# A DeltaNet layer with a ternary FFN on eight cores: xq by blocks, weight loads moved, strips under the down projection

## The chip, the cores and the metric

One Trainium2 chip, all 8 cores, each with one sequence of 2048 tokens and the same weights. Nothing passes between the cores. The time is the device time of the slowest core in microseconds, median of the runs.

## The reference

The layer is an attention without softmax and an FFN with ternary weights, each followed by a residual sum and a layer norm (NH = 16 heads of D = 128, chunks of 64 tokens; FFN width 8192, model width 2048).

```
# attention, per head and chunk, state0 = 0, u = sigmoid(x Wb) * (x Wv)
att = where(tril, q @ k.T, 0)
o = att @ u + q @ state.T
state = state + u.T @ k
x = layernorm(x + concat(o) @ Wo)
# FFN
z = (x - mean) / sqrt(var + 1e-8)
s = 127 / max(abs(z)); xq = clip(round(s * z), -128, 127) / s
p = silu(xq @ sign(W_g).T) * (xq @ sign(W_u).T)
y = layernorm(x + p @ sign(W_d).T)
```

## The kernel before

The program is written out by hand: one instruction list for each engine, with semaphores between them, and three queues of transfers (SyncE's, ScalarE's, GpSimd's). The order of the instructions in the lists sets everything.

**Attention.** It runs in 16 steps m (four groups of heads by four blocks of 512 tokens). A step is 16 products of 16 matmuls: for w = 0 to 3 (q, k, beta, v) four banks j each (`proj`, L588 and L593). Product (w, j) waits for ScalarE's copy of product (w-1, j). ScalarE copies q, k and the sigmoid of beta (L476 to L480). The scan of step m-1 is laced in between. Weight blocks (4 MB each, cast from float32 to bfloat16 by the transfer) are loaded by GpSimd in four quarters (`load_w`, L238) into six slots; block i takes the slot of block i-6 and waits until that is used up. Step m uses blocks 4*(m//4) to 4*(m//4)+3. Token blocks come by `load_x` (L231) for the first four steps, later from a copy in memory.

**Signs of the FFN weights.** Beside the attention 76 of 192 strips (1 MB of float32 each) are turned to signs. ScalarE does it in `sign_strip` (L462), from two buffers, each refilled after its sign; in steps 1 to 14 after the copies of w = 0 to 2, by `strips_due`, two for each 4.4 products. Two strips make a unit, in one of two buffers `s8`. GpSimd's `unit` either stores it (`w8d`, L247: the last 4 of 12 units) or first makes four sums of it (L252 to L257) and stores those (`w8g`, L260: the first 8 of 12). ScalarE's first strip of unit n waits until unit n-2 is stored. On GpSimd units stand by the step and w in which they fall due; the weight loads of the next group stand in steps 3, 7, 11 and 15, one after the units of each w, and blocks 4 and 5 at the start, ahead of `load_x(2)`.

**Output projection and xq.** 16 blocks of 128 tokens (`out_proj`, L661). For each, VectorE adds the residual (L814), ScalarE normalises (L497), scales (L509) and rounds (L515), TensorE transposes (L676), and VectorE's `evac_xq` (L855) copies the block out: the first 8 blocks straight into the four xq tiles, the last 8 through two staging tiles `xqs`, from which SyncE's `store_xq` (L316) writes them to memory. An xq tile has 8 chunks of 512 tokens, so a block of 128 is a run of 128 in each chunk (256 bytes). SyncE also stores the normalised rows (`store_h`), loads the next rows (`load_xin`) and the first FFN weight triples.

**FFN.** Two passes over 1024 tokens with 8 stages each (qq = 0 to 15). A stage is 8 quads (gate and up in turn, `quad`) and a down projection of 32 products (`down`, L754: 8 blocks tb of 4). A quad is a 2x2 product with 7 multiplications instead of 8: 7 products of 8 matmuls (L729) on one triple `gu` of 0.9 MB, loaded by SyncE (`load_gu`) into a ring of three. The fourth product waits for ScalarE's copy of the first (`p1`, L540). ScalarE then makes the silu of the gate (L551). VectorE does the other sums, and under the down projection adds to eight float32 accumulators (L982), 1 MB each, which SyncE loads (`load_acc`) in quad 2 of stage 0, right behind the down weights (`load_wd`). SyncE's order in each quad: the triple three quads ahead, which waits for the quad whose slot it takes; in quad 2 also `load_wd`, which for pass 0 waits until the units are stored. The other 116 strips are signed by ScalarE in the quads from stage 0 on, two in each, until they are done. Pass 1 reads all signs back from memory.

The lines of the change are `gpsimd_program`, `sync_program`, `scalar_program`, the matmul in `tensor_program`'s `quad`, and `evac_xq` in `vector_program`.

Of the kernel before, what the change touches and what calls it, by code (L numbers as in the profile page):

```python
# [41 lines left out]
def build():  # L42
# [16 lines left out]
    sxq = dram("sxq", [4, 128, 8 * 512], F16)  # L59
# [6 lines left out]
    with stack:  # L66
# [28 lines left out]
        xqs = [at(f"xqs_{i}", 2048, F16, C0 + 28672 + i * 4096) for i in range(2)]  # L95
# [38 lines left out]
        s_xqs = [sem(f"xq_out{i}") for i in range(2)]  # L134
# [80 lines left out]

        def strips_due(m, i):

            return min(NSA, ((m - 1) * 12 + i + 1) * NSA // 166)
# [5 lines left out]
        def gpsimd_program(e):  # L224
# [44 lines left out]
            load_w(4)  # L269
            load_w(5)  # L270
            load_x(2)
            units = 0
            for m in range(1, NM):
                for w in range(4):
                    while units < strips_due(m, min(w * 4 + 3, 11)) // 2:
                        unit(units)
                        units += 1
                    if m % 4 == 3 and m + 3 + w < 20:
                        load_w(m + 3 + w)
                if m == 1:  # L280
                    load_x(3)
            for n in range(units, NUNIT):
                unit(n)


        def sync_program(e):
# [25 lines left out]
            def store_xq(b):  # L312
                e.wait_ge(v_tr, 2 * (b + 1))
                cs = slice((b % 4) * 128, (b % 4 + 1) * 128)
                for k in range(2):
                    e.dma_start(sxq[k * 2 + b // 4 - 2].rearrange("p (d s) -> p d s", d=8)[:, :, cs],  # L316
                                xqs[b % 2][:, k * 1024:(k + 1) * 1024].rearrange(
                                    "p (d s) -> p d s", d=8)).then_inc(s_xqs[b % 2], 16)
# [13 lines left out]
            def load_gu(n):  # L332
# [3 lines left out]
                elif n == NRING - 1:  # L336
                    for i in range(2):
                        e.wait_ge(s_xqs[i], 128)
# [51 lines left out]
            for b in range(NB):  # L390
# [11 lines left out]
                if b == 10:  # L402
                    load_gu(0)
                    load_gu(1)
            for b in (13, 14, 15):
                store_xq(b)
            load_gu(2)
            for ps in range(2):
                for q in range(NE):
                    qq = ps * NE + q  # L410
                    for i in range(8):
# [3 lines left out]
                        if i == 2:  # L415
                            load_wd(qq)
                            if qq == 0:
                                for tb in range(8):
                                    load_acc(0, tb)
# [10 lines left out]
                    if qq == NE - 1:  # L430
                        e.wait_ge(t_gu, 7 * 64)
                        for k in range(2):
# [9 lines left out]
        def scalar_program(e):  # L442
# [4 lines left out]
            def sign_strip(i):  # L447
# [15 lines left out]
                if i + 2 < NSTRIP and i + 2 != NSA and i + 2 != NSA + 1:  # L463
                    e.wait_ge(a_sg, i + 1)
                    load_strip(i + 2)

# [22 lines left out]
            for b in range(NB):  # L489
# [12 lines left out]
                             bias=stats[:, 89:90]).then_inc(a_sd2, 1)  # L502
                e.wait_ge(v_sc, b + 1)
# [30 lines left out]
            for qq in range(2 * NE):  # L534
                for i in range(8):
                    n, pair, is_u = qq * 8 + i, qq * 4 + i // 2, i % 2
                    e.wait_ge(t_gu, 7 * n + 1)
                    if n:
                        e.wait_ge(v_u2, n)
                    e.activation(p1_sb[:, :], ffn_bank(is_u, 0)[:, :], AF.Identity).then_inc(a_p1, 1)  # L540
# [3 lines left out]
                    if not is_u:  # L544
                        for k in range(4):
# [3 lines left out]
                            if qq and i == 0 and k == 0:  # L549
                                e.wait_ge(t_d, 32 * qq)  # L550
# [519 lines left out]
```

## Time and profile before

| what | value |
|---|---|
| median of 3 runs | 3861.61 us |
| lowest and highest run | 3854.06 and 4218.75 us |
| the profiled execution | 3865.07 us |
| its span, slowest core (core 6) | 3863.5 us |
| spans of the 8 cores | 3833.7 to 3863.5 us |
| TensorE busy | 3659.3 us (95%) |
| VectorE, ScalarE, GpSimd busy | 1594.7, 849.9, 614.4 us |

The profile is one execution, seen on its slowest core. Times in it are us from the start of the span. PE is TensorE, DVE VectorE, ACT ScalarE, POOL GpSimd and SP SyncE; L729 is line 729 of the kernel before. In a row `pr<-xq,gu` names what is written and what is read (buffer numbers left out); `x8` merges eight instructions; a bracket gives the idle time before the first and what ended it. A matmul's own time overlaps the next one's, so the pace of a stream is read from a merged row. "DMA to landing" is the time from issue until the data are there. The median takes in the one run far above the other two.

### The profile page before, as it was taken

The numbers are of one execution on the slowest core, as the hardware profiler recorded it, in microseconds if no ns is written. First come the engines' busy times: TensorE is split into PE (matmuls) and PEld (weight loads), VectorE is DVE, ScalarE is ACT, GpSimd is POOL, SyncE is SP. The second block draws the span as 40 slices with busy tenths as digits, with TensorE's granted clock in tenths as the row PEclk, the third lists the DMA queues.
The fourth block names the chain that finished last, engine by engine and source line by source line (L and its number), as shares of the span: only waits on it lengthen the run. The fifth ranks groups of instructions, "written<-read, shape, count | busy, mean of one in ns | idle before, by whom it ended". The sixth has DMA issues, their size and how long they took to land.

```text
span 3863.5 us, 48207 instructions; the slowest of 8 cores (3833.7 to 3863.5 us)
## 1 busy us (share of the span) xinstructions
PE 3659.3 (95%) x17888; PEld 1693.5 (44%) x17888; DVE 1594.7 (41%) x2408; ACT 849.9 (22%) x892; POOL 614.4 (16%) x454
## 2 busy tenths in 40 slices
PE   6998998989999759999999999999999999999998
PEld 2444444444444324444444444444444444444443
DVE  0121111111266524444444444457554454444546
ACT  0222232323144322322313223212110010010112
POOL 1350340431100130421405115000000000000000
PEclk9999999999999879999999999999999999999999
DMA  9988596595545682945639457343421121220212
GB/s 174 217 240 215 169 229 185 190 230 175 139 159 163 198 308 96 308 135 210 233 134 309 141 196 257 126 138 107 166 98 60 39 89 35 73 80 29 89 70 88
DMA packets 117443, 608.33 MB, mean 157 GB/s; under 512 B 29792, under 2 KB 29920, under 8 KB 81376
## 3 DMA queue, kind: packets, MB, share of 16 engines
q1 hardware_dynamic: 61632, 277.90, 21.8%
q10 hardware_dynamic: 27648, 201.34, 16.1%
q0 software_dynamic: 27936, 126.01, 13.3%
q8 instruction: 150, 2.46, 0.3%
q14 instruction: 77, 0.63, 0.1%
HBM read 525.66 MB, written 130.03 MB: 170 GB/s over the span
## 4 chain that ended last, share of the span: by engine, by line
PE 79%; DMA 13%; ACT 2%; POOL 1%; issue 1%; DVE 1%; another core or an unknown queue 1%; DVEq 0%; ACTq 0%; SPq 0%; POOLq 0%
PE pr L729 16%; PE pb L729 15%; PE pb L754 11%; PE pr L754 11%; PE pr L588 10%; PE pr L593 9%; DMA stripf<-wf 4%; DMA w8g<-s 4%; PE pr L661 4%; ACT s L462 2%; DMA w8d<-s 1%; DMA w<-wa 1%; DMA sh<-xin 1%; DMA sxq<-xqs 1%
## 5 line engine op out<-in xcount | busy, mean ns | idle before, releaser
L729 PE MATMUL pr<-xq,gu 128*128 128x512 f16 x2048 | 486.5, 386 | 82.9 <-DMA gu<-w8g 51.1
L593 PE MATMUL pr<-w,xt 128*128 128x512 bf16 x2048 | 459.6, 383 | 51.7 <-ACT u L480 51.7
L588 PE MATMUL pr<-xt,w 128*128 128x512 bf16 x2048 | 457.9, 382 | 36.0 <-DMA w<-wa 36.0
L729 PE MATMUL pb<-xq,gu 128*128 128x512 f16 x2048 | 476.0, 380 | 9.9 <-ACT p L540 8.5
L754 PE MATMUL pr<-wd,p 128*128 128x512 fp8e4 x2048 | 452.5, 379 | 0.0
L754 PE MATMUL pb<-wd,p 128*128 128x512 fp8e4 x2048 | 452.5, 379 | 0.0
L462 ACT ACTIVATE s<-stripf 128x2048 fp8e4<-128x2048 f32 x192 | 365.9, 1906 | 385.8 <-DMA stripf<-wf 190.5
L729 PE MATMUL pr<-sum_t,gu 128*128 128x512 f16 x1536 | 355.9, 382 | 0.0
L729 PE MATMUL pb<-sum_t,gu 128*128 128x512 f16 x1536 | 352.9, 379 | 0.3 <-DVE u L897 0.3
L729 PEld LDWEIGHTS pr<-xq,gu 128*128 128x128 fp8e4 x2048 | 201.9, 99 | 333.5 <-issue 100.0
L593 PEld LDWEIGHTS pr<-w,xt 128*128 128x128 bf16 x2048 | 199.5, 99 | 285.5 <-issue 62.7
L588 PEld LDWEIGHTS pr<-xt,w 128*128 128x128 bf16 x2048 | 199.0, 99 | 268.2 <-issue 44.4
L540 ACT ACTIVATE p<-pr 128x512 f32<-128x512 f32 x64 | 38.2, 597 | 1246.2 <-PE pr L729 1241.7
L729 PEld LDWEIGHTS pb<-xq,gu 128*128 128x128 fp8e4 x2048 | 199.8, 98 | 254.3 <-issue 16.8
L754 PEld LDWEIGHTS pr<-wd,p 128*128 128x128 bf16 x2048 | 200.5, 98 | 241.6
L754 PEld LDWEIGHTS pb<-wd,p 128*128 128x128 bf16 x2048 | 200.3, 98 | 241.7
L252 POOL TENSOR_TENSOR s<-s 128x1024 fp8e4<-128x1024 fp8e4 x64 | 127.9, 1998 | 1023.2 <-ACT s L462 1023.2
L982 DVE SCALAR_TENSOR_TENSOR acc<-pb,iscol,acc 128x512 f32<-128x512 f32 x256 | 191.0, 750 | 230.5 <-PE pb L754 230.5
L982 DVE SCALAR_TENSOR_TENSOR acc<-pr,iscol,acc 128x512 f32<-128x512 f32 x256 | 191.3, 750 | 221.6 <-PE pr L754 221.6
L551 ACT ACTIVATE p<-pr 128x512 bf16<-128x512 f32 x256 | 152.2, 597 | 480.9 <-DVE pr L877 460.6
L661 PE MATMUL pr<-w,ot 128*128 128x512 bf16 x1024 | 228.7, 384 | 11.2 <-DVE xin L814 11.2
L729 PEld LDWEIGHTS pr<-sum_t,gu 128*128 128x128 fp8e4 x1536 | 151.5, 99 | 185.3 <-issue 7.7
(80 smaller groups left out, 2563.9 us busy)
## 6 DMA issues: line engine op xcount, KB each, us to landing
stripf<-wf ACTq DMA_DIRECT2D x192, 1024.0 KB, 9.2
gu<-w8g SPq DMA_DIRECT2D x128, 896.0 KB, 6.3
w8g<-s POOLq DMA_DIRECT2D x64, 896.0 KB, 10.7
w<-wa POOLq DMA_DIRECT2D x80, 512.0 KB, 41.4
wd<-w8d SPq DMA_DIRECT2D x64, 512.0 KB, 8.7
xt<-sx SPq DMA_DIRECT2D x12, 2048.0 KB, 12.5
w8d<-s POOLq DMA_DIRECT2D x32, 512.0 KB, 9.3
xin<-x SPq DMA_DIRECT2D x16, 1024.0 KB, 6.2
```

Of the source, the lines that this page charges most:

```text
L252: e.tensor_tensor(s1, a21, a22, op=ALU.add, saturate=False).then_inc(g_s[0], 1)
L462: e.activation(out, src, AF.Sign, saturate=False).then_inc(a_sg, 1)
L540: e.activation(p1_sb[:, :], ffn_bank(is_u, 0)[:, :], AF.Identity).then_inc(a_p1, 1)
L551: e.activation(p_sb[:, fc * 1024 + th * 512:fc * 1024 + (th + 1) * 512], ffn_bank(0, k)[:, :], AF.Silu).then_inc(a_silu, 1)
L588: mm = e.matmul(pr[j][:, :], wbuf[blk % 6][:, j * 2048 + dc * 128:j * 2048 + (dc + 1) * 128], xt[par][:, dc * 512:(dc + 1) * 512], start=( ...
L593: mm = e.matmul(pr[j][:, :], xt[par][:, dc * 512 + j * 128:dc * 512 + (j + 1) * 128], wbuf[blk % 6][:, dc * 512:(dc + 1) * 512], start=(dc ...
L661: mm = e.matmul(pr[dg][:, :], ot[t % 2][:, fc * 512 + (b % 4) * 128:fc * 512 + (b % 4 + 1) * 128], wbuf[wo_slot(dg)][:, fc * 512:(fc + 1) ...
L729: mm = e.matmul(ffn_bank(is_u, k)[:, :], w[:, a * 1024 + d * 128:a * 1024 + (d + 1) * 128], x[:, d * 512:(d + 1) * 512], start=(d == 0 and ...
L754: mm = e.matmul(down_bank(tb, dg)[:, :], p_sb[:, kc * 1024 + tb * 128:kc * 1024 + (tb + 1) * 128], wd_w[dg][:, kc * 512:(kc + 1) * 512], s ...
L982: e.scalar_tensor_tensor(acc[tb][:, cs], down_bank(tb, dg)[:, :], iscol[:, ps * 8 + tb:ps * 8 + tb + 1], acc[tb][:, cs], op0=ALU.mult, op1 ...
```

## The change

It lays xq out in blocks of 128 tokens (8 chunks of 128 in a row), so that a block is one run of 1024 elements for VectorE's copy and the stores; the moving operand of a gate or up matmul is then four runs of 128. Two more staging tiles (in the space of `ot_0`, later `p`) hold blocks 12 to 15. On GpSimd the loads of blocks 4 and 5 move behind the units of step 1 and `load_x(3)`, and the loads of steps 3, 7, 11 each stand one w later, the last in the next step. On SyncE `load_gu(2)` moves ahead of the last three xq stores, and the accumulators of pass 0 are loaded one in each quad. On ScalarE the first `p1` copy moves ahead of the last block's scalings, and the strips of the FFN are signed 8 under each down projection from stage 0 and 9 in the quads of a stage from stage 1.

```diff
-        xqs = [at(f"xqs_{i}", 2048, F16, C0 + 28672 + i * 4096) for i in range(2)]
+        xqs = [at(f"xqs_{i}", 2048, F16, C0 + 28672 + i * 4096) for i in range(2)] + [
+            at(f"xqs_{i}", 2048, F16, B0 + i * 4096) for i in range(2, 4)]
...
+        def i_xqs(b):
+            return b % 2 + (2 if b >= 12 else 0)
...
             load_x(1)
-            load_w(4)
-            load_w(5)
             load_x(2)
...
                         unit(units)
                         units += 1
-                    if m % 4 == 3 and m + 3 + w < 20:
-                        load_w(m + 3 + w)
+                    if m % 4 == 3 and w and m + w + 2 < 20:
+                        load_w(m + w + 2)
+                    elif m % 4 == 0 and w == 0:
+                        load_w(m + 5)
                 if m == 1:
                     load_x(3)
+                    load_w(4)
+                    load_w(5)
...
                 for k in range(2):
-                    e.dma_start(sxq[k * 2 + b // 4 - 2].rearrange("p (d s) -> p d s", d=8)[:, :, cs],
-                                xqs[b % 2][:, k * 1024:(k + 1) * 1024].rearrange(
-                                    "p (d s) -> p d s", d=8)).then_inc(s_xqs[b % 2], 16)
+                    e.dma_start(sxq[k * 2 + b // 4 - 2][:, cs], xqs[i_xqs(b)][:, k * 1024:(k + 1) * 1024],
+                                ).then_inc(s_xqs[i_xqs(b)], 16)
...
                 elif n == NRING - 1:
                     for i in range(2):
-                        e.wait_ge(s_xqs[i], 128)
+                        e.wait_ge(s_xqs[i], 64)
...
+                if b == 15:
+                    load_gu(2)
             for b in (13, 14, 15):
                 store_xq(b)
-            load_gu(2)
...
                             load_wd(qq)
-                            if qq == 0:
-                                for tb in range(8):
-                                    load_acc(0, tb)
+                        if qq == 0:
+                            load_acc(0, i)
...
+            def copy_p1(n):
+                e.wait_ge(t_gu, 7 * n + 1)
+                if n:
+                    e.wait_ge(v_u2, n)
+                e.activation(p1_sb[:, :], ffn_bank(n % 2, 0)[:, :], AF.Identity).then_inc(a_p1, 1)
...
+                if b == NB - 1:
+                    copy_p1(0)
                 e.wait_ge(v_sc, b + 1)
...
+                            if n in (4, 6) and k == 0:
+                                e.wait_ge(s_xqs[n // 2], 64)
                             e.activation(p_sb[:, fc * 1024 + th * 512:fc * 1024 + (th + 1) * 512],
                                          ffn_bank(0, k)[:, :], AF.Silu).then_inc(a_silu, 1)
-                            if k in (0, 2) and strips < NSTRIP:
+                            if qq and k == 0 and strips < NSTRIP:
                                 sign_strip(strips)
                                 strips += 1
                     else:
-                        for k in range(2):
-                            if strips < NSTRIP:
+                        for k in range(2 if i == 7 else 1):
+                            if qq and strips < NSTRIP:
                                 sign_strip(strips)
                                 strips += 1
...
+                for tb in range(8):
+                    if strips < NSTRIP:
+                        e.wait_ge(t_d, qq * 32 + tb * 4 + 1)
+                        sign_strip(strips)
+                        strips += 1
...
-                                      x[:, d * 512:(d + 1) * 512],
+                                      x[:, :].rearrange("p (b c) -> p b c", b=4)[
+                                          :, :, d * 128:(d + 1) * 128],
...
-                    if b >= 10:
-                        e.wait_ge(s_xqs[b % 2], 32 * (b // 2 - 4))
+                    if b in (10, 11, 14, 15):
+                        e.wait_ge(s_xqs[i_xqs(b)], 32)
                     e.tensor_copy(dst, src).then_inc(v_tr, 1)
```

## Rows read from the trace of the kernel before

**Rows 1.** The page: span; busy time of each engine.

```profile
span 3863.5 us, 48207 instructions; the slowest of 8 cores (3833.7 to 3863.5 us)
...
PE 3659.3 (95%) x17888; PEld 1693.5 (44%) x17888; DVE 1594.7 (41%) x2408; ACT 849.9 (22%) x892; POOL 614.4 (16%) x454
```

**Rows 2.** Waits of PE: who <- for whom: us, times, longest.

```profile
PE pr L593 <- ACT u L480: 51.7, 4, 15.1
PE pr L729 <- DMA gu<-w8g: 51.1, 2, 36.6
...
PE pr L729 <- ACT p L540: 31.8, 9, 8.6
PE pr L661 <- DVE xin L814: 11.2, 2, 8.4
```

**Rows 3.** Timeline of PE, attention: start, us, instruction, [idle before].

```profile
104.03 0.39 PE L612 MATMUL pb<-ident_sb,k 128*128 128x128 bf16 x4
104.25 0.39 PE L616 MATMUL pb<-q,k 128*128 128x128 bf16 x4
...
161.68 6.06 PE L593 MATMUL pr<-w,xt 128*128 128x512 bf16 x16 [9.02 <-ACT u L480]
```

**Rows 4.** Chain that ended last, attention: start, us, what.

```profile
126.97 31.47 DMA w8g<-s
```

**Rows 5.** Timeline of ACT, attention.

```profile
158.52 1.91 ACT L462 ACTIVATE s<-stripf 128x2048 fp8e4<-128x2048 f32 x1 [20.09 <-DMA w8g<-s]
```

**Rows 6.** Line L247, w8d stores from 870 to 960, four of them.

```profile
DMA to landing us min/median/max: 7.3/8.0/10.3
```

**Rows 7.** Line L238, attention weight quarters, two stretches: count, issue times, landing.

```profile
L238 POOL DMA_DIRECT2D w<-wa x16: 565/649/714, 3.8 to 12.7; - x16
...
DMA to landing us min/median/max: 18.6/46.7/66.6
...
L238 POOL DMA_DIRECT2D w<-wa x16: 527/546/565, 505.8 to 544.4; - x16
...
DMA to landing us min/median/max: 11.0/41.0/59.4
```

**Rows 8.** Timeline of PE, attention to FFN.

```profile
1306.04 1.89 PE L729 MATMUL pr<-xq,gu 128*128 128x512 f16 x8
...
1320.01 3.57 PE L729 MATMUL pr<-xq,gu 128*128 128x512 f16 x8 [8.63 <-ACT p L540]
...
1358.54 3.25 PE L729 MATMUL pr<-xq,gu 128*128 128x512 f16 x8 [14.46 <-DMA gu<-w8g]
...
1446.11 3.57 PE L729 MATMUL pr<-xq,gu 128*128 128x512 f16 x8 [36.63 <-DMA gu<-w8g]
```

**Rows 9.** Timeline of ACT, last token block.

```profile
1312.04 0.28 ACT L501 ACTIVATE stats<-stats 128x1 f32<-128x1 f32 x1
...
1319.29 0.58 ACT L540 ACTIVATE p<-pr 128x512 f32<-128x512 f32 x1
```

**Rows 10.** Line L316, xq stores: count, issue, waiters, landing; then the page's `gu` loads.

```profile
L316 SPq DMA_DIRECT2D sxq<-xqs x16: 512/664/2556, 1259.0 to 1336.4; - x16
...
  DVE xqs L855: 12.8, 2
...
DMA to landing us min/median/max: 4.4/6.6/15.0
...
gu<-w8g SPq DMA_DIRECT2D x128, 896.0 KB, 6.3
```

**Rows 11.** Chain that ended last, FFN: first products of stages 1, 7, 9, 10.

```profile
1527.64 12.09 PE pr L729 x56
...
2484.09 12.09 PE pr L729 x56
...
2788.85 12.09 PE pr L729 x56
...
2940.79 12.09 PE pr L729 x56
```

More of the change, by code:

```diff
@@ L58, in build @@
     sh = dram("sh", [S, D], F32)
-    sxq = dram("sxq", [4, 128, 8 * 512], F16)
+    sxq = dram("sxq", [4, 128, 4 * 1024], F16)
     sis = dram("sis", [S], F32)
@@ L133, in build @@
         s_h = [sem(f"h_out{i}") for i in range(2)]
-        s_xqs = [sem(f"xq_out{i}") for i in range(2)]
+        s_xqs = [sem(f"xq_out{i}") for i in range(4)]
         s_xqr = [sem(f"xq_in{i}") for i in range(2)]
@@ L313, in store_xq @@
                 e.wait_ge(v_tr, 2 * (b + 1))
-                cs = slice((b % 4) * 128, (b % 4 + 1) * 128)
+                cs = slice((b % 4) * 1024, (b % 4 + 1) * 1024)
                 for k in range(2):
-                    e.dma_start(sxq[k * 2 + b // 4 - 2].rearrange("p (d s) -> p d s", d=8)[:, :, cs],
-                                xqs[b % 2][:, k * 1024:(k + 1) * 1024].rearrange(
-                                    "p (d s) -> p d s", d=8)).then_inc(s_xqs[b % 2], 16)
+                    e.dma_start(sxq[k * 2 + b // 4 - 2][:, cs], xqs[i_xqs(b)][:, k * 1024:(k + 1) * 1024],
+                                ).then_inc(s_xqs[i_xqs(b)], 16)
             def share_is(ps):
@@ L431, in sync_program @@
                         e.wait_ge(t_gu, 7 * 64)
+                        for i in range(4):
+                            e.wait_ge(s_xqs[i], 64)
                         for k in range(2):
@@ L536, in scalar_program @@
                     n, pair, is_u = qq * 8 + i, qq * 4 + i // 2, i % 2
-                    e.wait_ge(t_gu, 7 * n + 1)
                     if n:
-                        e.wait_ge(v_u2, n)
-                    e.activation(p1_sb[:, :], ffn_bank(is_u, 0)[:, :], AF.Identity).then_inc(a_p1, 1)
+                        copy_p1(n)
                     late = [t for t in range(8) if qq == NE and i and max(t - 1, 0) == i - 1]
@@ L728, in quad @@
                     for d in range(8):
-                        mm = e.matmul(ffn_bank(is_u, k)[:, :],
+                        mm = e.matmul(ffn_bank(is_u, k)[:, :].rearrange("p (b s) -> p b s", b=4),
                                       w[:, a * 1024 + d * 128:a * 1024 + (d + 1) * 128],
-                                      x[:, d * 512:(d + 1) * 512],
+                                      x[:, :].rearrange("p (b c) -> p b c", b=4)[
+                                          :, :, d * 128:(d + 1) * 128],
                                       start=(d == 0 and j in (0, 1, 2, 4)), stop=(d == 7),
@@ L844, in evac_xq @@
                     bank = pb[(b % 2) * 2 + half]
-                    src = bank[:, :].bitcast(BF16).rearrange("p (d s) -> p d s", d=8)
+                    src = bank[:, :].bitcast(BF16)
                     if b < 8:
-                        dst = xq[half][b // 4][:, :].rearrange("p (d s) -> p d s", d=8)[
-                            :, :, (b % 4) * 128:(b % 4 + 1) * 128]
-                    else:
-                        dst = xqs[b % 2][:, half * 1024:(half + 1) * 1024].rearrange(
-                            "p (d s) -> p d s", d=8)
+                        dst = xq[half][b // 4][:, (b % 4) * 1024:(b % 4 + 1) * 1024]
+                    else:
+                        dst = xqs[i_xqs(b)][:, half * 1024:(half + 1) * 1024]
                     e.wait_ge(t_tr, 2 * b + half + 1)
-                    if b >= 10:
-                        e.wait_ge(s_xqs[b % 2], 32 * (b // 2 - 4))
+                    if b in (10, 11, 14, 15):
+                        e.wait_ge(s_xqs[i_xqs(b)], 32)
                     e.tensor_copy(dst, src).then_inc(v_tr, 1)
```

## The prediction, made before the changed kernel was run

> **What bounds the kernel now.** I read the page first: TensorE is busy for 3659.3 of 3863.5 us [rows 1]. So the time is the product stream plus the places where it stands still. The wait list of TensorE, read next, names them [rows 2]: 51.7 us in four waits on ScalarE's beta copies (L480), 51.1 us in two waits for an FFN weight triple (`gu`), 31.8 us in nine waits on the first-product copy (L540), 11.2 us on the residual sum. Then I went to the place of each.
>
> In the attention the first wait is 9.02 us at 161.68 [rows 3]. ScalarE was late there because its sign of a strip had stood 20.09 us for a store `w8g` [rows 5], and the chain shows that store out for 31.47 us [rows 4]. Undisturbed, such a store lands in 7.3 to 10.3 us [rows 6]. What lies between is the queue: GpSimd's stores go in one line with its attention weight loads, and these are large. So the four waits are weight loads standing ahead of a store that ScalarE needs.
>
> Between attention and FFN TensorE stands at 1320.01 for 8.63 us, at 1358.54 for 14.46 and at 1446.11 for 36.63 [rows 8]. In the FFN a stage is eight quads and a down projection. In pass 1 one takes 2940.79 - 2788.85 = 151.9 us; stages 1 to 6, from 1527.64 to 2484.09, took 956.5, which is 44.8 more than six clean ones [rows 11]: the short waits on L540, where strips stand ahead of the copy on ScalarE.
>
> A wait also costs what follows it at the low clock: eight products take 1.89 us at 1306.04, but 3.57 after the wait at 1320.01, 3.25 at 1358.54, 3.57 at 1446.11 [rows 8]; the sixteen at 161.68 took 6.06 instead of 3.6 [rows 3], 2.4 us more. I add 1.4 to 2.4 us a wait for this.
>
> **The change part by part.** The sum is made against the profiled execution, 3865.07 us (span 3863.5 and 1.6 around it); that is 3.5 over the median of the runs, 3861.61.
>
> *Weight loads on GpSimd.* A projection step is 16 products of 16 matmuls; 56 matmuls take 12.09 us [rows 11], 0.216 each, and two fours of scan matmuls of 0.22 go with two products [rows 3]: (32 x 0.216 + 0.44) / 2 = 3.68 us a product, 59 a step. A block is four quarter loads. Sixteen quarters issued from 3.8 to 12.7 landed from 22.4 to 79.3: 3.8 us each with no strips beside them; sixteen issued from 505.8 to 544.4 landed from 516.8 to 603.8: 5.8 us each beside strips and stores [rows 7].
>
> Step 1 loses `load_w(4)`, `load_w(5)` ahead of its stores, so the 9.02 us go. But they now stand, behind `load_x(3)`, ahead of the stores of step 2: 12 quarters at once. Strip 8 falls due after product 8 of that step (29.4 us in) and waits for the store of unit 2, issued behind all twelve. TensorE gets on to product 12 (44.2 us in), which needs the beta copy behind that sign. The queue runs at 5.8 us a quarter for the first 29 us (5 quarters) and, as ScalarE then stands and loads no strips, at 3.8 for the other 7 (27 us); the store adds 3, sign and copy 2.5: 61.5 - 44.2 = 17.3, taken as 18. Bounds: all at 3.8 gives 7, all at 5.8 gives 31.
>
> In steps 4, 8 and 12 the other three waits (51.7 - 9.0 = 42.7, 14.2 each) came from 16 quarters ahead of the store. Now 12 stand ahead, 4 x 5.8 = 23 us less, but the first starts a unit of strips later, some 15 us (two strips are due every 4.4 products). The store lands 8 us earlier and 6.2 us of each wait stay: 18.6. Bounds 0 and 14.2 each.
>
> Before: 51.7 and low clock 2.4 + 3 x 1.7 = 59.2. After: 18 + 18.6 and low clock 2.4 + 3 x 1.5 = 43.5. Gain 16 (between -21 and +49).
>
> *Blocks of 128 tokens, four staging tiles, the early `load_gu(2)` and `copy_p1(0)`.* The contiguous store moves the same bytes in runs of 2 KB instead of 256 bytes. Stores of `xqs` landed in 4.4 to 15.0 us, and VectorE stood 12.8 us for two of them [rows 10]; I take 3 us off the first of these, which is what reaches TensorE in the 11.2 us of `xin` waits. The rest is set by SyncE's order and stays.
> `copy_p1(0)` no longer stands behind the last block's two scalings. ScalarE is free for it at 1312.3, against 1319.29 [rows 9], so 7.0 of the 8.63 go, with 1.7 of low clock: 8.7. Late next is VectorE, which has that block's scales to finish before the sum that the sixth product wants; two products and the transposes cover it.
> `load_gu(2)` stood behind the last xq store, issued at 1336.4 and 15.0 us on its way [rows 10]; now it goes ahead of three of them, and the two staging tiles it overwrites are stored by then, so its wait holds up nothing. 14.46 and 1.4 go: 15.9.
>
> *Accumulator loads one per quad.* Eight loads of 1 MB, issued at once in quad 2, stand on SyncE's queue ahead of the next triple: this is the 36.63 us, with 2.0 of low clock: 38.6. Spread, each triple has 1 MB ahead of it and two quads (24 us) of lead. The last accumulator is loaded under the down projection, well ahead of its use. Boundary in all: 3 + 8.7 + 15.9 + 38.6 = 66; if the spread loads still held a triple up by one landing, 6.3 us [rows 10], 60.
>
> *Strips under the down projection.* In stages 1 to 6 a quad now has one strip instead of two, and a stage moves 9 strips beside its triples, 8 beside the down projection where ScalarE and the queues have little else. A sign is 1.91 us [rows 5]; under the down projection there are 6.9 us for each. A strip has some 24 us to land instead of about 12. I leave 10 of the 44.8 us and take 35 (bounds 0 and 45).
> What is late next: 76 strips are signed before the FFN; stage 0 adds 8, each later one 17, so after stage 6 there are 186 of 192, and the last is signed in quad 5 of stage 7, where before there were 188 and all were done by quad 1. `load_wd` of stage 7 waits on SyncE, at quad 2, for the store of the last unit, and the triple of quad 6 is queued behind it. In quad 5: copy and sign 4.3, issue 0.5, store 8.0 [rows 6], two issues 0.7, triple 6.3 [rows 10]: 19.8 us against 12.1 for the quad. TensorE stands 8 us and loses 1.5 at the low clock: 9.5 lost (5 to 12).
>
> *The moving operand.* The 7168 gate and up products (128 quads of 56) now read it as four runs of 128 columns. The trace has none such. Runs that cost nothing extra give 0. Four transposes of 128 columns start 0.22 us apart from the next four [rows 3], against 0.216 for one matmul of 512: at most 6 ns each by that, 41 us. Four separate ones take 0.39 with their drain: 1250 us if nothing overlapped. I take 0, the stream's own pace, since the 128-column ones already keep it within 2%.
> The Trainium skill (Advanced Engine Details and Errata, Memory Cachelines) says that any non-contiguous access pattern slows matmuls significantly, but says so of PSUM; for SBUF it prices a change of 16-byte line, and a run of 256 bytes changes line as often as an unbroken row. By the first sentence taken widely the change loses, by the second it costs nothing; the row of the 128-column matmuls sides with the second.
>
> Sum: 16 + 66 + 35 - 9.5 = 107.5; 3865.1 - 107.5 = 3757.6, less 3.5 for the median: 3754.
>
> **The rivals.**
> *A. GpSimd's queue is clear (no attention waits).* For it: a strip load comes only every 7 us, so the quarters may run nearer 3.8. Against: 5.8 was measured with the same company. The attention gains up to 59, 43 more than taken: 3711. Chance 0.18.
> *B. The waits only move.* Step 2 costs 31, steps 4, 8 and 12 keep 14.2 each: the attention loses 21 instead of gaining 16. For it: the same loads and stores share one queue. Against: four quarters fewer are ahead. That is 37 more: 3791. If instead the strips keep half of their 35: 3772. Chance 0.18 together.
> *C. The broken moving operand binds.* Place: L729, all 7168 matmuls of the FFN; from 107.5 / 7168 = 15 ns each (7%) the kernel is slower than before; at 0.39 us each the time is 3754 + 1250, about 5000. Against: the 128-column rows. Chance 0.04. The Trainium skill's PSUM sentence, read widely, belongs here.
> The change doing less than it says has no rival of its own: the queue orders are written out.
>
> **How the numbers follow.** Forecast 0.60, A 0.18, B 0.18, C 0.04. The predicted time is the forecast's, 3754; its own range is 3730 to 3778 (half of each end of the attention and of the strips). The range reaches to A and to B: 3708 to 3795, which leaves C and the tails out. A measurement of this kernel tells about 2% (77 us, 3784) from no change. Faster: the forecast 0.59, A 0.18, B 0.06, in all 0.83. Within: 0.13. Slower: 0.04.
>
> **What would show it.** In the changed profile: the `gu` waits at the boundary gone; stage 0 of the FFN near 156 us instead of 1527.64 - 1306.04 = 221.6 [rows 8, 11]; no wait on L480 in step 1 but one of 10 to 25 us in step 2, and three short ones in steps 4, 8, 12; stages 1 to 6 at 152 to 155 us; one `gu` wait of 5 to 12 us in stage 7, quad 6; eight L729 products still 1.89 us. Wrong: a wait of 14 us left in steps 4, 8 and 12, no wait in step 2, or L729 products above 0.22 us apart.

## The result and the profile after

The changed kernel takes 3761.08 to 3763.77 us where the kernel before takes 3854.06 to 3865.07: a ratio of 0.9754 with a 95% interval of 0.9725 to 0.9782, faster by 84 to 106 us; on the 3861.61 of the median before that is 3767, where 3754 was forecast with a range of 3708 to 3795. Here and below, runs in which the cores of a die showed a lower granted clock are left out; with two such runs, 3874.34 and 3986.97, the median over the changed kernel's four timed runs is 3819.06, outside that range. A repetition on another chip gave 0.9727 [0.9698, 0.9755]. The profiled execution is one of 3763.77 us.

The page of the changed kernel, its span, busy times and the landing times of three large streams (last number):

```profile
span 3762.2 us, 48265 instructions; the slowest of 8 cores (3741.9 to 3762.2 us)
...
PE 3645.0 (97%) x17888; PEld 1691.7 (45%) x17888; DVE 1595.5 (42%) x2408; ACT 849.7 (23%) x892; POOL 613.9 (16%) x454
...
stripf<-wf ACTq DMA_DIRECT2D x192, 1024.0 KB, 7.0
gu<-w8g SPq DMA_DIRECT2D x128, 896.0 KB, 4.7
w8g<-s POOLq DMA_DIRECT2D x64, 896.0 KB, 7.8
```

TensorE runs the same 17888 matmuls and is busy for 14 us less [rows 1]. These three streams land sooner than before (9.2, 6.3 and 10.7 us on the page of the kernel before), though both pages give the same 608 MB. The waits of PE in the changed kernel (us in total, times, longest):

```profile
PE pr L616 <- ACT u L496: 44.5, 4, 22.1
...
PE pr L684 <- DVE xin L838: 10.2, 2, 8.2
PE pr L752 <- DVE pr L931: 4.9, 1, 4.9
PE pr L752 <- DMA gu<-w8g: 3.6, 1, 3.6
PE pb L752 <- DVE xqs L877: 2.4, 1, 2.4
PE pr L752 <- ACT p L481: 1.6, 1, 1.6
```

L616 is L593 of before, L684 was L661, L752 was L729, L496 was L480, L481 was L540 [rows 2]. The triples went from 51.1 to 3.6 us, the first-product copy from 31.8 to 1.6. The beta copies went only from 51.7 to 44.5. Of the two VectorE waits in the FFN the one of 4.9 us is new; the one of 2.4 us was 1.1.

The same in order of time, the timeline of PE:

```profile
223.60 9.35 PE L616 MATMUL pr<-w,xt 128*128 128x512 bf16 x32 [22.06 <-ACT u L496]
...
1266.96 16.80 PE L684 MATMUL pr<-w,ot 128*128 128x512 bf16 x64 [8.22 <-DVE xin L838]
...
1299.20 1.89 PE L752 MATMUL pr<-xq,gu 128*128 128x512 f16 x8
...
1306.12 1.89 PE L752 MATMUL pr<-xq,gu 128*128 128x512 f16 x8 [1.57 <-ACT p L481]
...
1317.29 3.46 PE L752 MATMUL pr<-xq,gu 128*128 128x512 f16 x8 [4.95 <-DVE pr L931]
...
1327.48 5.22 PE L752 MATMUL pb<-xq,gu 128*128 128x512 f16 x16 [2.38 <-DVE xqs L877]
...
2453.45 3.33 PE L752 MATMUL pr<-xq,gu 128*128 128x512 f16 x8 [3.60 <-DMA gu<-w8g]
```

After 1327.48 no wait stands in stage 0: the two of 14.46 and 36.63 us [rows 8] are gone. Stage starts come from the chain that ended last (start, us, what), with 12.09 us for the 56 matmuls of a quad as before:

```profile
1465.65 12.09 PE pr L752 x56
...
2377.32 12.09 PE pr L752 x56
...
2687.53 12.09 PE pr L752 x56
```

So the 101.3 us between the two spans are made up like this (before from [rows 8, 11]; stages 7 and 8 are taken together, since no row shown has their border, and in the traces the whole loss is in stage 7, 151.9 us before and 157.4 after):

| stretch | before | after | gained | forecast |
|---|---|---|---|---|
| up to the first quad | 1306.0 | 1299.2 | 6.8 | 19 (16 + 3) |
| stage 0 | 221.6 | 166.4 | 55.2 | 63 |
| stages 1 to 6 | 956.5 | 911.7 | 44.8 | 35 |
| stages 7 and 8 | 304.8 | 310.2 | -5.4 | -9.5 |

The sum is 101.4 against a forecast of 107.5. The question for the experiments is whether the parts belong to the edits that the prediction paid for them.

### The profile page after: what moved, and what is told of

Same layout as the page of the kernel before. It is cut to its first block, busy times and chain, and to the rows that moved or that the text cites. A ratio compares the mean times of both kernels' runs of the same rounds, so it can differ in the third digit from the quotient of the medians.

```text
span 3762.2 us, 48265 instructions; the slowest of 8 cores (3741.9 to 3762.2 us)
## 1 busy us (share of the span) xinstructions
PE 3645.0 (97%) x17888; PEld 1691.7 (45%) x17888; DVE 1595.5 (42%) x2408; ACT 849.7 (23%) x892; POOL 613.9 (16%) x454
## 4 chain that ended last, share of the span: by engine, by line
PE 89%; DMA 7%; ACT 1%; DVE 1%; POOL 1%; issue 1%; DVEq 0%; SPq 0%; ACTq 0%; POOLq 0%
PE pr L752 20%; PE pb L752 20%; PE pb L778 12%; PE pr L778 12%; PE pr L616 10%; PE pr L611 10%; PE pr L684 4%; DMA w8g<-s 3%; DMA w<-wa 1%; DMA w8d<-s 1%; DMA sxq<-xqs 1%; DMA sh<-xin 1%; DMA sis<-iscol 0%; ACT s L472 0%; PE pb L658 0%
## 5 line engine op out<-in xcount | busy, mean ns | idle before, releaser
L616 PE MATMUL pr<-w,xt 128*128 128x512 bf16 x2048 | 461.9, 385 | 44.5 <-ACT u L496 44.5
L752 PE MATMUL pr<-xq,gu 128*128 128x512 f16 x2048 | 476.5, 381 | 10.1 <-DVE pr L931 4.9
L752 PE MATMUL pb<-xq,gu 128*128 128x512 f16 x2048 | 475.0, 380 | 2.7 <-DVE xqs L877 2.4
L752 PE MATMUL pb<-sum_t,gu 128*128 128x512 f16 x1536 | 352.6, 379 | 0.3 <-DVE u L919 0.3
L752 PE MATMUL pr<-sum_t,gu 128*128 128x512 f16 x1536 | 352.7, 379 | 0.0
L616 PEld LDWEIGHTS pr<-w,xt 128*128 128x128 bf16 x2048 | 200.2, 99 | 280.0 <-issue 58.2
L752 PEld LDWEIGHTS pr<-xq,gu 128*128 128x128 fp8e4 x2048 | 200.8, 98 | 253.9 <-issue 14.5
L752 PEld LDWEIGHTS pb<-xq,gu 128*128 128x128 fp8e4 x2048 | 200.6, 98 | 246.0 <-issue 6.8
L481 ACT ACTIVATE p<-pr 128x512 f32<-128x512 f32 x64 | 38.2, 597 | 1047.6 <-PE pr L752 1047.6
L684 PE MATMUL pr<-w,ot 128*128 128x512 bf16 x1024 | 227.4, 382 | 10.4 <-DVE xin L838 10.2
L752 PEld LDWEIGHTS pr<-sum_t,gu 128*128 128x128 fp8e4 x1536 | 150.4, 98 | 181.5 <-issue 0.8
```

What stands on the lines that cost most here:

```text
L481: e.activation(p1_sb[:, :], ffn_bank(n % 2, 0)[:, :], AF.Identity).then_inc(a_p1, 1)
L616: mm = e.matmul(pr[j][:, :], xt[par][:, dc * 512 + j * 128:dc * 512 + (j + 1) * 128], wbuf[blk % 6][:, dc * 512:(dc + 1) * 512], start=(dc ...
L684: mm = e.matmul(pr[dg][:, :], ot[t % 2][:, fc * 512 + (b % 4) * 128:fc * 512 + (b % 4 + 1) * 128], wbuf[wo_slot(dg)][:, fc * 512:(fc + 1) ...
L752: mm = e.matmul(ffn_bank(is_u, k)[:, :].rearrange("p (b s) -> p b s", b=4), w[:, a * 1024 + d * 128:a * 1024 + (d + 1) * 128], x[:, :].rea ...
```

## The experiments

The clue lies in what a triple took to land. Kernel before, the triples issued in the window 1380 to 1440, with who waited and the time from issue to landing:

```profile
L345 SPq DMA_DIRECT2D gu<-w8g x3: 562/5342/10711, 1392.4 to 1409.6; - x3
...
  PE pr L729: 36.6, 1
...
DMA to landing us min/median/max: 40.5/51.5/53.5
```

The page of the changed kernel has 4.7 us as the median for the same load. The kernel before by windows (us, busy times by engine, granted clock, share of the DMA engines in use, GB/s):

```profile
1380.00:1420.00 40.00, 28.57 (x132) 12.63 (x130) 16.68 (x24) 11.62 (x11) 20.34 (x13) 0.91 0.99 333
1420.00:1450.00 30.00, 3.90 (x10) 1.45 (x11) 0.00 (x0) 1.28 (x1) 8.50 (x5) 0.50 0.97 354
```

The DMA engines were full: in use for 0.97 to 0.99 of the time, at 333 to 354 GB/s. Eight accumulators (8 MB) were in there, as the prediction says, but so were strips:

```profile
L445 ACTq DMA_DIRECT2D stripf<-wf x14: 334/334/364, 1317.5 to 1421.4; - x14
```

That is 14 MB, and six stores `w8g` made from them. The kernel before took 3849.6 to 3862.0 us on one of the chips and 3871.4 to 3885.6 on another, so kernels are compared by their ratio or on one chip. Stages come from single profiles, most of them on different chips; over the eight cores of one profile stage 0 varies by up to 10 us (213.5 to 221.4 in the kernel before, 158.4 to 166.3 in the changed one), so a few us between two profiles tell nothing.

**e9, the strips alone.** The kernel before, with only the strips moved.

```diff
-                            if k in (0, 2) and strips < NSTRIP:
+                            if qq and k == 0 and strips < NSTRIP:
...
-                        for k in range(2):
-                            if strips < NSTRIP:
+                        for k in range(2 if i == 7 else 1):
+                            if qq and strips < NSTRIP:
...
+                for tb in range(8):
+                    if strips < NSTRIP:
+                        e.wait_ge(t_d, qq * 32 + tb * 4 + 1)
+                        sign_strip(strips)
+                        strips += 1
```

> The kernel before with one part of the change: the sign strips leave the quads of stage 0 and go under the down projection, as in the changed kernel; layout, stores, weight loads, accumulators, copy of p1 and the third triple as before. Theory now: the strips of stage 0 filled ScalarE and the transfer queues, and made the copy, the triple and the accumulators late. Then stage 0 falls from 221 to 168-180 us, stages 1 to 6 to 151.9, the projection steps stay (first quad near 1315), and the kernel is 65-85 us faster than the kernel before on the same chip. Rival, the prediction's own attribution: the waits before quads 1 to 3 of stage 0 belong to the copy, the triple and the accumulators themselves. Then stage 0 stays above 200 us with waits of 8-37 us in front of its quads, and only the strips' own 35-45 us are gained, 40-50 us in all.

Measured: 3790.48 to 3795.59 us, 0.9777 [0.9758, 0.9796], so 79 to 94 us faster than before. This kernel's timeline of PE (L734 is L729 of before) and its triples issued in the window 1370 to 1420:

```profile
1324.97 3.57 PE L734 MATMUL pr<-xq,gu 128*128 128x512 f16 x8 [8.63 <-ACT p L540]
...
1351.35 2.51 PE L734 MATMUL pr<-xq,gu 128*128 128x512 f16 x8 [2.80 <-DMA gu<-w8g]
...
1408.02 3.57 PE L734 MATMUL pr<-xq,gu 128*128 128x512 f16 x8 [6.47 <-DMA gu<-w8g]
...
DMA to landing us min/median/max: 10.7/20.6/30.3
```

The eight accumulators still go out at once and the third triple still stands behind the last xq store, but their waits fall from 36.63 to 6.47 and from 14.46 to 2.80 [rows 8]. (The three waits of stage 0 stand inside quad 0 and before quads 2 and 6; the expectation's "quads 1 to 3" places them wrongly.) The last xq store, 15.0 us on its way before [rows 10], is not held up any more; the landing times of the last eight xq stores in e9:

```profile
DMA to landing us min/median/max: 2.6/4.5/5.5
```

Stage 0 takes 179.3 us, stages 1 to 6 151.9 each, stage 7 160.3. By windows the DMA engines are no longer full:

```profile
1380.00:1420.00 40.00, 33.53 (x143) 14.45 (x142) 14.74 (x22) 4.07 (x7) 0.00 (x0) 0.87 0.77 263
```

What follows: the strips alone give most of the gain, also of the two triple waits that the prediction paid to other edits. Only the copy's 8.63 is untouched. The gain is a little more than the theory gave; the prediction's attribution falls.

**e10, strips and accumulators.** As e9, with the accumulators one in each quad:

```diff
-                            if qq == 0:
-                                for tb in range(8):
-                                    load_acc(0, tb)
+                        if qq == 0:
+                            load_acc(0, i)
```

> As the run with the strips alone, and with the accumulator loads one per quad. Theory now: a further 5-12 us beside the strips alone (what the accumulators at once cost the changed kernel), so 75-95 us faster than the kernel before; what is left to the changed kernel's time is then only the weight loads of the projection steps, 10-18 us. Rival, the prediction's own attribution: a further 35-40 us beside the strips alone, the wait before quad 3 of stage 0.

Measured: 3783.34 to 3788.28 us, 0.9762 [0.9739, 0.9786], beside 3790.48 to 3795.59 for e9 on the same chip. So 3.5 us (middle runs) to 7.1 us (lowest runs) for the spread accumulators, at or below the low end of the theory and far from the 35 to 40 of its rival (whose "quad 3" is quad 6, as above). Only its times are used here.

**e2, the accumulators at once in the changed kernel.**

```diff
-                        if qq == 0:
-                            load_acc(0, i)
+                            if qq == 0:
+                                for tb in range(8):
+                                    load_acc(0, tb)
```

> The changed kernel with the eight accumulator loads issued together in quad 2 again. Theory: they stand on SyncE's queue ahead of the next triple, and one gu wait of 30 to 37 us comes back in stage 0, 32 to 39 us slower than the changed kernel (some 3800). Rival, strips and accumulators together filled the queues, and without strips in stage 0 the loads fit: a wait of under 15 us.

Measured: 3771.65 to 3774.74 us, 0.9729 [0.9685, 0.9772]. Its timeline has one wait of 5.69 us for a triple in stage 0 (at 1395.1, before quad 6), and stage 0 takes 170.0 us against 166.4. The theory's 30 to 37 us do not come back; its rival holds. Its triples issued between 1355 and 1400:

```profile
DMA to landing us min/median/max: 9.6/19.5/29.5
```

Eight accumulators ahead of a triple cost it some 25 us, and the three-quad lead of a triple nearly swallows that. The rest, from the 29.5 here or the 30.3 of e9 to the 53.5 of the kernel before, was strips and their stores.

**e3, the strips back in the quads**, all other edits kept (and the first of these strips waits until ScalarE has rounded the last token block):

```diff
-                            if qq and k == 0 and strips < NSTRIP:
+                            if k in (0, 2) and strips < NSTRIP:
...
-                        for k in range(2 if i == 7 else 1):
-                            if qq and strips < NSTRIP:
+                        for k in range(2):
+                            if strips < NSTRIP:
...
-                for tb in range(8):
-                    if strips < NSTRIP:
-                        e.wait_ge(t_d, qq * 32 + tb * 4 + 1)
-                        sign_strip(strips)
-                        strips += 1
```

> The changed kernel with the strips back in the quads, two in each from stage 0 on and none under the down projection. Theory: stages 1 to 6 go back to some 153 to 162 us, 30 to 45 us in all, stage 0 gets 5 to 15 longer, and the gu wait of stage 7 (3.6 us) goes: 35 to 55 slower than the changed kernel. Rival, the waits in stages 1 to 6 came from the accumulators and the late start of stage 0: under 10 slower.

Measured: 3826.27 and 3833.26 us, 0.9874 [0.9787, 0.9962]. By the ratio this is some 46 us above the changed kernel, and 56 to 69 us on its own chip (against e1 less the 10.6 us found below), so at or above the 35 to 55 of the theory. Waits of PE (L749 is L729 of before, L483 is L540), and a window of stage 0 (the last two numbers are the share of the DMA engines and GB/s):

```profile
PE pb L749 <- ACT p L483: 22.5, 8, 5.4
PE pr L749 <- ACT p L483: 16.9, 11, 3.5
...
PE pr L749 <- DMA gu<-w8g: 6.8, 1, 6.8
...
1380.00:1420.00 40.00, 33.16 (x135) 14.01 (x134) 14.68 (x22) 13.29 (x12) 22.82 (x14) 0.86 1.00 317
```

The copy waits are back (39.4 us; 40.3 in the kernel before, 31.8 [rows 2] and 8.5 in the other bank), and the DMA engines are full although the accumulators are spread. Stage 0 takes 186.6 us, stages 1 to 6 between 157.1 and 164.1. So in stage 0 the other edits alone take off 35.0 (221.6 to 186.6), the strips alone 42.3 (e9), and both together 55.2: the two do much of the same, and neither share can be added to the other.

**e7, the copy and the third triple late again**, in the changed kernel:

```diff
-                if b == 15:
-                    load_gu(2)
             for b in (13, 14, 15):
                 store_xq(b)
+            load_gu(2)
...
-                if b == NB - 1:
-                    copy_p1(0)
...
-                    if n:
-                        copy_p1(n)
+                    copy_p1(n)
```

> The changed kernel with the first p1 copy back behind the last block's scalings and load_gu(2) back behind the last xq store. Theory: 5 to 7 us for the copy and 10 to 16 for the triple come back, 15 to 24 slower than the changed kernel (some 3780). Rival, as with the accumulators these waits were lengthened by the strips of stage 0, which are gone: under 10 slower.

Measured: 3760.09 to 3763.02 us, 0.9758 [0.9735, 0.9782]: the time of the changed kernel, as far as two ratios tell (some 14 us). The stages tell more: over its eight cores stage 0 takes 164.8 to 165.9 us, in the changed kernel 158.4 to 166.3, so at most a few us came of the two edits. The copy's wait is back, and nothing else is there in stage 0; waits of PE (L748 is L729 of before):

```profile
PE pr L748 <- ACT p L480: 8.6, 1, 8.6
PE pr L748 <- DMA gu<-w8g: 3.8, 1, 3.8
```

The 3.8 is the wait of stage 7. The third triple, issued behind the last store, landed at 1333.2, before quad 2 began at 1333.8. In the changed kernel the early copy only brings TensorE sooner to a sum that VectorE has late; there VectorE's timeline reads:

```profile
1315.07 1.29 DVE L877 CAST xqs<-pb 128x1024 f16<-128x1024 bf16 x2 [4.46 <-DMA sxq<-xqs]
1316.45 0.70 DVE L931 TENSOR_TENSOR pr<-pr,u 128x512 f32<-128x512 f32 x1
```

It waits for the store of block 12 before it may fill that staging tile with block 14, and the sum stands behind. By the traces the early triple has a part in it, though it was not tried by itself: it is issued between the stores of blocks 12 and 13, and these four stores took 7.7 to 17.1 us to land, against 5.4 to 6.2 in e7, where the same copy of VectorE did not wait at all (10.3 us in two waits for xq stores there, 16.8 in four in the changed kernel).

**e5, four staging tiles for all eight blocks**, so that no tile is filled twice before block 12 (the early copy stays); the third triple then waits for its two tiles behind store 13:

```diff
-            return b % 2 + (2 if b >= 12 else 0)
+            return b % 4
...
-                if b == 15:
-                    load_gu(2)
...
+                if b == 13:
+                    load_gu(2)
...
-                    if b in (10, 11, 14, 15):
+                    if b >= 12:
```

> The changed kernel with the four staging tiles used in turn (block b in tile b % 4), so that only blocks 12 to 15 reuse a tile; load_gu(2) then stands behind the store of block 13. Theory: VectorE's waits for an xq store (9.9 us before block 10, 4.5 and 1.6 us in quads 0 and 1) come from the reuse of a tile two blocks later, and go; of TensorE's 8 us on the residual sum and its 5 and 2 us in stage 0 most goes: 10 to 18 us faster than the changed kernel (some 3748). Rival, SyncE's late row loads set these waits: VectorE waits on xin instead and no more than 5 us go.

Measured: 3741.95 to 3746.62 us, 0.9715 [0.9700, 0.9730], on the chip of e7: 14 to 21 us less than that, and 15 us less than the changed kernel by the ratios. Waits of PE:

```profile
PE pr L684 <- DVE xin L838: 2.5, 2, 1.7
...
PE pb L752 <- DVE xqs L877: 0.7, 1, 0.7
PE pr L752 <- DVE pr L931: 0.4, 1, 0.4
```

They were 10.2, 2.4 and 4.9 in the changed kernel. VectorE no longer waits for any xq store. So the residual-sum wait, too, was mostly VectorE standing for a store; what sets it is that a tile is filled again two blocks later. Stage 0 is now 156.9 on every core, what the prediction expected of the change.

**e6, the layout as before** (runs of 256 bytes in the stores, an unbroken row as moving operand), all else changed:

```diff
-                cs = slice((b % 4) * 1024, (b % 4 + 1) * 1024)
+                cs = slice((b % 4) * 128, (b % 4 + 1) * 128)
...
-                                      x[:, :].rearrange("p (b c) -> p b c", b=4)[
-                                          :, :, d * 128:(d + 1) * 128],
+                                      x[:, d * 512:(d + 1) * 512],
```

> The changed kernel with xq laid out as before (chunks of 512 tokens, stores in runs of 256 bytes, the moving operand one run of 512), all else as changed. Theory: the layout is worth nothing here, since the contiguous stores landed in 6 to 7 us as the broken ones did and a quad takes 12.09 us either way: within 4 us of the changed kernel, quads of 12.09 us. Rival, the runs of 2 KB free the queues: 8 to 20 us slower, stores of 9 us and more. Rival, the broken moving operand costs: faster, quads under 12.09.

Measured: 3756.14 and 3758.20 us, 0.9746 [0.9723, 0.9769], 2 to 7 us less than e7 on that chip. Eight quads take 96.7 us in both layouts, and VectorE stands 16.9 us in four waits for xq stores, as in the changed kernel (16.8). The layout brings nothing, on either side.

**e1, e11 and e12, the weight loads.** e1 is the changed kernel with the weight loads of before, e12 the same again, e11 the changed kernel itself beside it.

```diff
             load_x(1)
+            load_w(4)
+            load_w(5)
...
-                    if m % 4 == 3 and w and m + w + 2 < 20:
-                        load_w(m + w + 2)
-                    elif m % 4 == 0 and w == 0:
-                        load_w(m + 5)
+                    if m % 4 == 3 and m + 3 + w < 20:
+                        load_w(m + 3 + w)
...
-                    load_w(4)
-                    load_w(5)
```

> The changed kernel with the attention weight loads back where they stood before. Theory: these loads stand ahead of stores that ScalarE needs, and the move gave only part: waits on the beta copies go from 44.5 us back to about 52 (9 in step 1, 13 to 15 in steps 4, 8, 12, none of 22 in step 2), 10 to 18 us slower than the changed kernel (some 3775). Rival, the move cleared the queue and gave most of the 100: 40 or more slower. Rival, the move only shifted the waits: within 5 of the changed kernel.

> The changed kernel itself, so that the run with the old weight loads has it on the same chip. Both views expect its ratio to the kernel before at 0.973-0.978 and beta waits of 43-46 us in all.

> The changed kernel with the weight loads as before, a second time, beside the changed kernel on one chip, since different chips gave the two earlier times. Theory, from the beta waits of both traces (58 against 44 us): 10-18 us slower than the changed kernel beside it. Rival, from the ratios of the two earlier runs (0.9743 and 0.9754): within 5 us of it; the waits saved in the projection steps are given back at the residual sums or in stage 0.

Measured: e1 3775.23 to 3781.12 us, 0.9743 [0.9696, 0.9789], but the changed kernel was not run on that chip, and the ratios are too wide to tell the two apart. Side by side e11 took 3768.94 to 3774.54 and e12 3779.93 to 3785.70: 10.6 us between the middle ones of three runs. Waits of PE in e11 (L616) and then in e12 (L614):

```profile
PE pr L616 <- ACT u L496: 47.9, 4, 23.5
```

```profile
PE pr L614 <- ACT u L494: 59.7, 4, 18.0
```

11.8 us of waits, 10.6 us of time (5 to 17 from the nearest runs to the farthest): as far as three runs tell, nothing is given back. The rival falls.

**e4, one block of weights at a time**, spread over the steps:

```diff
+            placed = {(2, 1): (4,), (2, 3): (5,), (3, 1): (6,), (3, 2): (7,), (5, 0): (8,), (6, 0): (9,),
+                      (7, 1): (10,), (7, 2): (11,), (9, 0): (12,), (10, 0): (13,),
+                      (11, 1): (14,), (11, 2): (15,), (13, 0): (16,), (14, 0): (17,),
+                      (15, 1): (18,), (15, 2): (19,)}
...
+                    for i in placed.get((m, w), ()):
+                        load_w(i)
```

> The changed kernel with the weight blocks spread: at most one block between two units of signs, the blocks that are not yet needed in quiet steps (4 and 5 in step 2, 6 and 7 in step 3, 8 in step 5, 9 in step 6, and so on). Theory, what is queued ahead of a store sets the wait: the four waits on the beta copies (44.5 us, with their low clock about 51) fall under 10, 40 to 50 faster than the changed kernel (some 3715). Rival, the transfers as a whole are too many for these steps, wherever they stand: waits of 20 us or more stay.

Measured: 3731.26 and 3732.33 us, 0.9622 [0.9545, 0.9698]; on the same chip e1 took 3775.23 to 3781.12, so some 32 to 39 us less than the changed kernel (e1 less 10.6). Waits of PE:

```profile
PE pr L684 <- DVE xin L838: 16.2, 2, 8.5
PE pr L616 <- ACT u L496: 7.8, 1, 7.8
...
PE pr L616 <- ACT k L494: 2.3, 1, 2.3
```

The beta waits fall from 44.5 to 7.8 us (10.1 with the k copy, L494), though the same blocks are loaded. So the queue behind the weight loads was the cause, and the changed order had left most of it. The gain stays under the 40 to 50 of the theory. Some of it goes to the residual sums, 16.2 us against 10.2.

**e8, all of it together**: e4's placing (blocks 4 and 5 in step 1, w = 1, and step 2, w = 1), e5's tiles, the store and load of the 1024 scales moved from SyncE's queue to GpSimd's, the first two triples at blocks 13 and 14 and the third as in e5, and 18 instead of 17 strips in each stage from 1 on:

```diff
+            share_is(e, 0)
...
-                if b == 10:
-                    load_gu(0)
-                    load_gu(1)
+                if b in (13, 14):
+                    load_gu(b - 13)
...
-                        for k in range(2 if i == 7 else 1):
+                        for k in range(2 if i in (3, 7) else 1):
```

> All that the runs point to: weight blocks spread, block 4 in step 1 and block 5 early in step 2, the four tiles in turn, the shared scales sent by GpSimd's queue (idle there) instead of SyncE's, the first two triples issued three blocks later, and one strip more in each stage, so that all are signed by stage 6. Theory: waits on the beta copies under 5 us, residual-sum waits under 4, the gu wait of stage 7 gone: the span is then the 36 us of the start and the product stream, 55 to 75 us faster than the changed kernel (some 3695). Rival, the spread loads still meet the strips in step 3 and the boundary stays: some 3725.

Measured: 3695.67 to 3702.13 us, 0.9596 [0.9577, 0.9616]: 58 to 67 us below e7 on the same chip, faster than both kernels. Waits of PE beyond the start:

```profile
PE pr L682 <- DVE xin L836: 10.4, 2, 6.1
...
PE pr L614 <- DMA w<-wa: 1.3, 1, 1.3
```

No beta wait is left, stage 7 takes 151.9 us, stage 0 156.9. The time is the theory's; its "residual-sum waits under 4" is missed, 10.4 us of them are left (the last section shows behind what).

## Why the prediction was right and wrong

**The sum** was 107.5 us, the two profiled executions differ by 101.3, and the ratio gives 3767 for a forecast of 3754. That is right as a whole, and by luck in two ways: terms that were too large (up to the first quad by 12 us, stage 0 by 8) and too small (the strips by 10, stage 7 by 4) nearly cancel, and the largest, the boundary, was paid to the wrong edits and came out only because the edit that does it stood in the same change.

**The boundary is the step that failed**: "Eight loads of 1 MB, issued at once in quad 2, stand on SyncE's queue ahead of the next triple: this is the 36.63 us, with 2.0 of low clock: 38.6", and likewise the 14.46 us paid in full to the place of `load_gu(2)`. A queue's order tells what is ahead of a transfer, not how fast it drains. Ahead of the 36.63 us the DMA engines were full to 0.99 by three queues: strips on ScalarE's, units on GpSimd's, accumulators and triples on SyncE's. Ahead of the 14.46 us they were in use for 0.92 of the time from 1336 to 1352, where the last xq store was 15.0 us on its way; in e9 that store took 3.0. With the strips gone (e9) the same two waits are 6.47 and 2.80 us; with strips gone, spreading the accumulators is worth 3 to 7 us (e10, e2), and the early triple and copy next to nothing (e7). The stage 0 strips were moved by the change, but the prediction counted strips only where they showed as copy waits, in stages 1 to 6. The page of the kernel before has what would have told. In its chain that ended last the strip loads have 4% of the span, and after the change they are no longer named; and the median landing of these loads (last number), 7.0 us after the change, was:

```profile
stripf<-wf ACTq DMA_DIRECT2D x192, 1024.0 KB, 9.2
```
The Trainium skill (DMA: Bandwidth & Descriptors, Queues, rings and completion order) says that each DMA engine takes packets in turn from all the queues that have work. e9 agrees with it: emptying ScalarE's queue in stage 0 made the triples on SyncE's land in 10.7 to 30.3 us instead of 40.5 to 53.5.

**Early copy.** That 7.0 of its 8.63 us go was right, 1.57 stay. "Two products and the transposes cover" VectorE's sum was wrong: VectorE stood 4.46 us for a store, and TensorE waited 4.95 and 2.38 instead. And the early `load_gu(2)`, whose wait "holds up nothing", slowed the stores that were out beside it, as far as e7's trace tells. It is why stage 0 came to 166.4, not to 156; four tiles bring 156.9 (e5).

**Contiguous stores.** The 3 us were not there, TensorE's residual-sum waits are 11.2 us before, 10.2 after and 9.0 in e6 with the old runs of 256 bytes: VectorE stood 12.8 us in two waits for xq stores before [rows 10] and 16.8 in four after (16.9 in e6), and the landing times of `sxq` after are as before:

```profile
  DVE xqs L877: 16.8, 4
...
DMA to landing us min/median/max: 2.8/6.9/17.1
```

Their median was 6.6 [rows 10].

**Attention.** The mechanism was right: no wait in step 1, one of 22.06 in step 2 (18 forecast), three more of 22.4 in all (18.6 forecast). The gain was 10.6 us (e12 against e11) and not 16; what is left, 44.5 us, is more than the 36.6 of the sum in both places, 4 us in each. (A reading was off here, without effect on the sum: [rows 6] are `w8d` stores of 0.5 MB, and the store that ScalarE waits for is a `w8g` of 0.9 MB.) ScalarE's timeline and the chain show the step as forecast, a sign that stands for a store issued behind twelve loads; the row of ACT, then the piece of the chain (start, us, what):

```profile
220.44 1.91 ACT L472 ACTIVATE s<-stripf 128x2048 fp8e4<-128x2048 f32 x1 [32.92 <-DMA w8g<-s]
...
174.94 45.41 DMA w8g<-s
```

**Strips in stages 1 to 6.** 44.8 us were gained, all there was; the 10 left over by caution were not needed. **Stage 7** lost 5.4 us, forecast 5 to 12 with 9.5: the strip in quad 5, the store and the triple came as described, but the store landed in 4.5 us and the triple in 5.4 where the sum used 8.0 and 6.3. **Moving operand.** 0 was right: 56 matmuls take 12.09 us after as before, and e6 takes the same 96.7 for eight quads. Of the two sentences of the Trainium skill (Advanced Engine Details and Errata, Memory Cachelines) this agrees with the one on SBUF; the one on PSUM does not reach to this moving operand, which lies in SBUF. Rival C is out. Of A (clear queue) and B (waits only move) neither came: 7 us fewer of beta waits against 52 in A.

## What to carry to other kernels

Before a wait is paid to the transfer that stands ahead of it, look at the window's DMA share: where it is near 1, as it was here (0.97 to 0.99), count all the traffic there, and ask which of it isn't due yet. Waits of one full stretch were not additive here (35.0 and 42.3 us alone, 55.2 together): take the largest edit first and price the others in what is left. And before a store is made faster, see whether its tile is refilled at once: using the four tiles in turn was worth 14 to 21 us, contiguous runs nothing.

## What was not expected of the hardware

A store of 1024 scales of four bytes (`sis<-iscol`) slows the transfers beside it. In the changed kernel's chain it has 18.06 us, and the loads and stores of the rows (`xin`) between 1150 and 1260 have these landing times:

```profile
1209.01 18.06 DMA sis<-iscol
...
DMA to landing us min/median/max: 3.8/5.5/17.5
```

The 17.5 is the load of 1 MB issued at 1208.6, just ahead of the scales; the one before it, at 1193.9, took 4.8. Nothing else large was on its way: from 1209 to 1213 the DMA engines were busy all the time and moved 39 GB/s. In the kernel before a row load beside the same store took 12.9 us, and the store 19.4. In e8 the same store went out earlier and on GpSimd's queue; GpSimd waited 19.6 us for it, and the transfers of the rows near it took 19.5 and 26.3, though there a load of 2 MB (`ot<-so`) was out as well. So it doesn't look like a matter of the issuing queue; the residual-sum waits of 10.4 us left in e8 come right behind it. That the count of small packets does it was not tried by itself.

And a triple of 0.9 MB, in the same quads of stage 0 and on the same queue, landed in 4.4 to 6.5 us in the changed kernel and in 40.5 to 53.5 in the one before: here a transfer's time was set more by its company than by its size.
